# Dividing attention outputs channel by query, with the sums spread by a product, in a fused pair of transformer blocks

## What was changed

In the first block's runs, EVT on TensorE is no longer a transpose: a product of `pick_sum`, a matrix of ones and zeros, with `o_sb` puts each head's sum on the partitions of all its channels, still channels by queries. VectorE takes the reciprocal of the whole bank in place and multiplies `o_sb` by it. The projection reads `o_sb` directly; its weights `o1` and `o2` are loaded by 40 small transfers to the partitions where the channels lie (zeros elsewhere), at places of their own. outT and its copy on ScalarE are gone. The biases get their own semaphore, for which GpSimd waits instead of for all weights. The first three chunks of maxima get their own places for NM, MT and MD, and several numbers of the table change.

```diff
 # the table AT
-    "ln": 5,
+    "ln": 4.5,
-    "norm": 3,
+    "norm": 3.5,
...
-    "rows_cross": 56,
+    "rows_cross": 57,
-    "vctx": 12,
+    "vctx": 12.2,
-    "outT": 6.5,
-    "out": 9.2,
+    "out": 7.2,
-    "outTc": 6.5,
-    "outc": 8.7,
+    "outc": 7.4,
-    "cv": 13.5,
+    "cv": 11.5,
-    "vtext_by": 2,
+    "vtext_by": 2.5,
-    "cam2_4": 23.7,
+    "cam2_4": 22.2,
-    "rows_act": -27,
+    "rows_act": -28.5,
+    "NM_dve_0": 1,
+    "MT_pe_0": 1.4,
+    "MT_act_0": 2,
+    "MD_sp_0": 2.2,
+    "NM_dve_1": 1.6,
+    "MT_pe_1": 4.5,
...
-    "v_0": 9.3,
+    "v_0": 7.8,
-    "qk1_1": 5.4,
+    "qk1_1": 0.4,
-    "vctx_0": 22,
-    "context_0": -32.8,
+    "vctx_0": 23,
+    "context_0": -33,
-    "ident_bf": -21,
+    "ident_bf": -19,
-    "lay_late": -28.5,
+    "lay_late": -28.3,
+    "weights_o": -6,
+    "weights_o_by": 2.5,
-    "mx_early_1": 0,
+    "mx_early_1": 3,
-    "mx_step_2": 1,
+    "mx_step_2": 0.5,
...
 # Plan
+        for i, (n, g) in enumerate((n, g) for n in ("o1", "o2") for g in range(5)):
+            self.sp.append((AT["weights_o"] + AT["weights_o_by"] * i, ("weights_o", n, g)))
...
     def after_self(self, b, end):
-        self.plain(end + AT["outT"], "outT", "self", b)
         self.plain(end + AT["out"], "out", 0, b)
...
-        o_tok = ring("o_tok", 2, [128, TT, D])
+        o_tok = [w_kctx[:, :].rearrange("p (t d) -> p t d", t=TT), sb("o_tok", [128, TT, D])[:, :, :]]
+        pick_sum = sb("pick_sum", [128, 2, 128])
...
 # SyncE
+                elif name == "weights_o":
+                    n, g = args
+                    sp.wait_ge(cleared, max(CLEARED_NO[w_o] for w_o in ("o1", "o2")))
+                    half, place = SELF.o_place[g]
+                    for k in range(GH):
+                        sp.dma_start(wide[n][HW * k + 9 * place:HW * k + 9 * place + 8, half, :], w[n][8 * (GH * g + k):8 * (GH * g + k) + 8, :])\
+                            .then_inc(w_rest, 16)
...
 # TensorE
-                elif name == "outT":
-                    f_name, b = args
-                    bank = bank_for(*step)
-                    pe.wait_ge(*emptied_at("EVT", plan.turn_no[args]))
-                    turn(bank, o_tok[0 if f_name == "self" else 1], TT, 128)
                 elif name == "out":
                     k, b = args
                     all_weights()
                     bank = bank_for(*step)
-                    before = ("outT", ("self", "cross")[k], b)
-                    pe.wait_ge(*emptied_at(*before))
-                    project_tok(bank, oT[oT_no[before] % 2], wide[("o1", "o2")[k]])
+                    turn_w = plan.turn_no[("self", "cross")[k], b]
+                    pe.wait_ge(*emptied_at("EVT", turn_w))
+                    project_tok(bank, o_sb[turn_w % 2][:, :].rearrange("p (c t) -> p c t", c=2), wide[("o1", "o2")[k]])
...
                     pe.wait_ge(o_read, turn_w + 1)
+                    if f.dh == 8:
+                        pe.wait_ge(ident_ready, 1)
+                        for half in range(2):
+                            last = project(bank[:, half * N:(half + 1) * N], pick_sum[:, half, :], o_sb[turn_w % 2][:, half * N:(half + 1) * N],
+                                           start=True, stop=True)
+                        last.then_inc(misc_full, 1)
+                        continue
...
 # VectorE
                     if f.dh == 8:
-                        sets = [(e, sum(1 for place in f.o_place if place[0] == e)) for e in range(2)]
-                        for e, n in sets:
-                            by_set = view[:, :, e, :, 0:9 * n].rearrange("p t k (s c) -> p t k s c", c=9)
-                            last = nc.vector.reciprocal(over[:, :, 12 * e:12 * e + GH * n].rearrange("p t (k s) -> p t k s", s=n), by_set[:, :, :, :, 8])
-                        link(last)
-                        for t in range(nqt):
-                            for e, n in sets:
...
-                                last = nc.vector.tensor_tensor(heads, by_set[:, :, :, 0:8], factor.unsqueeze(3).broadcast_to([128, GH, n, 8]), ALU.mult)
-                        last.then_inc(emptied["D"], 1)
+                        link(nc.vector.reciprocal(bank[:, :], bank[:, :]))
+                        nc.vector.tensor_tensor(o_sb[turn_w % 2][:, :], o_sb[turn_w % 2][:, :], bank[:, :], ALU.mult).then_inc(emptied["D"], 1)
...
 # GpSimd, before the first bias
-                        pool.wait_ge(w_rest, 16 * N_REST)
+                        pool.wait_ge(w_bias, 16 * N_BIAS)
```

More of the change, by code:

```diff
@@ L176 @@
     "fin": 11.7,
-    "rows_act": -27,
+    "rows_act": -28.5,
[5 more added lines that the diff above has]
+    "MT_pe_1": 4.5,
+    "MT_act_1": 3.5,
+    "MD_sp_1": 3.5,
+    "NM_dve_2": 1.6,
+    "MT_pe_2": 2.5,
+    "MT_act_2": 3.5,
+    "MD_sp_2": 3.5,
     "self_0": -40.5,
@@ L208 @@
     "vones_1": -29.8,
-    "kones_0": -61,
+    "kones_0": -61.2,
     "kones_1": -41,
@@ L241 @@
     "warm_3": -57,
-    "warm_4": -38,
+    "warm_4": -33,
     "warm_5": -35,
     "warm_6": -33,
-    "warm_7": -30,
-    "warm_8": -28,
+    "warm_7": -31,
+    "warm_8": -36,
     "warm_9": -25,
@@ L378, in attention @@
                 self.dve.append((at + AT["mx_read"] + 0.3 * (j % f.tiles), ("MX", *key)))
[L379 to L382, removed]
+            own = f"_{c}" if c < len(FIRST_CHUNKS) else ""
+            self.dve.append((end + AT["NM_dve" + own], ("NM", c)))
+            self.pe.append((end + AT["MT_pe" + own], ("MT", c)))
+            self.act.append((end + AT["MT_act" + own], ("MT", c)))
+            self.sp.append((end + AT["MD_sp" + own], ("MD", c)))
     def norm(self, k, b, at):
@@ L438, in after_cross @@
     def after_cross(self, b, end):
-        self.plain(end + AT["outTc"], "outT", "cross", b)
         self.plain(end + AT["outc"], "out", 1, b)
@@ L573, in two_blocks @@
         cakv_scr = [nc.dram_tensor(f"cakv_scr_{b}", [CA, 2 * D], F32, kind="Internal").ap() for b in range(B)]
-        w_first, w_ctx, w_in, w_rest = (sem(n) for n in ("w_first", "w_ctx", "w_in", "w_rest"))
+        w_first, w_ctx, w_in, w_bias, w_rest = (sem(n) for n in ("w_first", "w_ctx", "w_in", "w_bias", "w_rest"))
         laid, laid_ctx, laid_late, cleared = (sem(n) for n in ("laid", "laid_ctx", "laid_late", "cleared"))
@@ L615, in two_blocks @@
         hT_no = {s[1:]: i for i, s in enumerate(s for s in plan.act if s[0] == "lnT" or s[0:2] == ("hi", "xT"))}
-        oT_no = {s: i for i, s in enumerate(s for s in plan.act if s[0] in ("outT", "cam2T", "hsumT"))}
+        oT_no = {s: i for i, s in enumerate(s for s in plan.act if s[0] in ("cam2T", "hsumT"))}
         rows_no = {(f.name, b): i for i, (f, b) in enumerate((f, b) for f, b, _ in runs if f is not CAM)}
@@ L743, in load_rows @@
                 queue.dma_start(k_to[start:start + copies * f.dh, :], k_src).then_inc(done, 16)
-        N_FIRST, N_CTX, N_LATE, N_REST = 1 + 2 + 3, 3 + 2, 4 + 2, 4 + 2 + 3 + 4
+        N_FIRST, N_CTX, N_LATE, N_BIAS, N_REST = 1 + 2 + 3, 3 + 2, 4 + 2, 4, 2 + 1 + 2 * 20 + 4
         LAID, LAID_CTX, LAID_LATE = 4, 3, 2 * 2
@@ L778, in _ @@
                     if args[0] == 0:
-                        sp.wait_ge(cleared, CLEARED_NO["Wout"])
+                        sp.wait_ge(cleared, max(CLEARED_NO[n] for n in ("o1", "o2", "Wout")))
                         for n, src in (("o1", "o1_b"), ("o2", "o2_b"), ("ff2", "ff_b2"), ("out", "b_out")):
-                            sp.dma_start(biases[n][:, :], w[src].rearrange("(o n) -> o n", o=1).broadcast_to([128, D])).then_inc(w_rest, 16)
+                            sp.dma_start(biases[n][:, :], w[src].rearrange("(o n) -> o n", o=1).broadcast_to([128, D])).then_inc(w_bias, 16)
                         for n in ("v2", "Wv"):
                             sp.dma_start(thin[n][0:CD, :], w[n]).then_inc(w_rest, 16)
-                        for n in ("o1", "o2", "Wout"):
-                            sp.dma_start(wide[n][0:HALF, :, :], w[n].rearrange("(c p) n -> p c n", c=2)).then_inc(w_rest, 16)
+                        sp.dma_start(wide["Wout"][0:HALF, :, :], w["Wout"].rearrange("(c p) n -> p c n", c=2)).then_inc(w_rest, 16)
                     else:
@@ L1233, in _ @@
                     nc.scalar.copy(cakv[96:128, :], bank[96:128, 0:2 * D]).then_inc(emptied["A"], 1)
-                elif name in ("outT", "hsumT"):
+                elif name == "hsumT":
                     act.wait_ge(misc_full, m + 1)
@@ L1325, in _ @@
                     dve.wait_ge(w_first, 16 * N_FIRST)
+                    by_tile = ident[:, :].rearrange("p (k r) -> p k r", k=GH)
+                    for half in range(2):
+                        n = sum(1 for place in SELF.o_place if place[0] == half)
+                        to = pick_sum[:, half, :].rearrange("p (k r) -> p k r", k=GH)
+                        nc.vector.tensor_copy(to[:, :, 0:9 * n].rearrange("p k (s c) -> p k s c", c=9),
```

(19 more changed lines are left out.)

## The program it belongs to

```python
def _attn(x, ctx, wq, wk, wv, wo, bo, heads):
    ...
    sim = jnp.einsum('bhid,bhjd->bhij', q, k) * scale
    a = jax.nn.softmax(sim, axis=-1)
    out = jnp.einsum('bhij,bhjd->bhid', a, v)
    out = out.transpose(0, 2, 1, 3).reshape(b, n, heads * dh)
    return out @ wo + bo
h1 = _ln(x, n1_g, n1_b)
x = _attn(h1, h1, q1, k1, v1, o1_w, o1_b, heads) + x
h2 = _ln(x, n2_g, n2_b)
x = _attn(h2, context, q2, k2, v2, o2_w, o2_b, heads) + x
h3 = _ln(x, n3_g, n3_b)
proj = h3 @ ff_w1 + ff_b1
a, g = jnp.split(proj, 2, axis=-1)
ff = a * jax.nn.gelu(g, approximate=False) @ ff_w2 + ff_b2
return ff + x
```

## Where the time went without the edit

| what | before |
|---|---|
| time, median of 3 runs | 858.28 us (857.74 to 859.47) |
| the profiled execution's own time, and its span | 854.92 us, 853.1 us |
| TensorE busy | 771.5 us (90%) |
| VectorE busy | 588.9 us (69%) |
| ScalarE busy | 528.6 us (62%) |
| GpSimd busy | 265.7 us (31%) |
| chain that ended last, by engine | TensorE 66%, VectorE 19%, ScalarE 8%, issue 5% |
| mean granted TensorE clock | 0.977 |

### Profiler output for the unedited kernel

How to read it: one execution, slowest core, us unless ns; L and a number is a source line. 1 busy time by engine, 2 the same in 40 slices (tenths; PEclk the granted TensorE clock), 3 DMA queues, 4 the chain that set the end, 5 groups by cost and what they waited for, 6 DMA issues and landing times.

```text
span 853.1 us, 24589 instructions
## 1 busy us (share of the span) xinstructions
PE 771.5 (90%) x10074; PEld 404.1 (47%) x10074; DVE 588.9 (69%) x1227; ACT 528.6 (62%) x1069; POOL 265.7 (31%) x295
## 2 busy tenths in 40 slices
PE   8779999889898888989999999989899998999996
PEld 6434444444343334444444444445445565555554
DVE  7676776658777776676767676767438657777772
ACT  4236666646555666767676666767766655656654
POOL 6653565652344211131221122131414312111111
PEclk9969999989899999999999999999999999999999
DMA  6552434333334121111111111110333333444410
GB/s 140 147 151 75 131 106 114 80 116 85 99 95 122 38 66 37 36 42 37 37 45 48 49 47 51 37 26 19 86 87 100 92 99 110 130 119 126 134 33 16
DMA packets 65771, 68.40 MB, mean 80 GB/s; under 512 B 16088, under 2 KB 59740, under 8 KB 63932
## 3 DMA queue, kind: packets, MB, share of 16 engines
q1 hardware_dynamic: 64988, 66.04, 28.0%
q10 hardware_dynamic: 672, 0.80, 0.3%
HBM read 46.61 MB, written 19.78 MB: 78 GB/s over the span
## 4 chain that ended last, share of the span: by engine, by line
PE 66%; DVE 19%; ACT 8%; issue 5%; POOL 1%; DMA 0%; ACTq 0%; DVEq 0%; POOLq 0%
PE misc L886 26%; PE o_bank L1138 14%; PE mx_bank L1082 11%; DVE neg_max L1376 10%; PE st_bank L1113 9%; ACT probs L1297 3%; DVE rest L1352 2%; PE misc L897 1%; ACT hT L1192 1%; PE misc L1149 1%; PE misc L1060 1%; PE misc L1061 1%; DVE x_sb L1358 1%; PE misc L1094 1%; DVE ctx_sb L1438 1%
## 5 line engine op out<-in xcount | busy, mean ns | idle before, releaser
L1376 DVE TENSOR_REDUCE neg_max<-mx_bank 128x1 f32<-128x512 f32 (+3 forms) x640 | 412.2, 683 | 166.1 <-PE mx_bank L1082 165.1
L1297 ACT ACTIVATE probs<-st_bank 128x512 f32<-128x512 f32 (+1 forms) x672 | 357.2, 570 | 176.0 <-PE st_bank L1113 174.1
L1082 PE MATMUL mx_bank<-k_rows,q_rows 48*128 48x256 bf16 (+2 forms) x768 | 180.5, 346 | 29.6 <-DVE neg_max L1376 25.5
L1138 PE MATMUL o_bank<-probs,v_rows 128*32 128x256 f32 (+2 forms) x2688 | 177.4, 380 | 1.1 <-ACT probs L1297 1.0
L1113 PE MATMUL st_bank<-q_rows,k_rows 64*128 64x256 bf16 (+1 forms) x1216 | 150.2, 278 | 12.1 <-ACT probs L1297 10.8
L1082 PEld LDWEIGHTS mx_bank<-k_rows,q_rows 48*128 48x128 bf16 (+1 forms) x768 | 49.8, 95 | 122.2 <-DVE neg_max L1376 90.4
L1113 PEld LDWEIGHTS st_bank<-q_rows,k_rows 64*128 64x128 bf16 (+1 forms) x1216 | 58.6, 98 | 101.1 <-issue 49.5
L1138 PEld LDWEIGHTS o_bank<-probs,v_rows 128*32 128x32 f32 (+1 forms) x2688 | 74.9, 111 | 61.3 <-issue 29.0
L886 PE MATMUL misc<-hT,w_ff 128*32 128x256 f32 x1280 | 77.4, 381 | 3.2 <-ACT hT L1192 3.2
L1510 POOL TENSOR_TENSOR ff_buf<-ff_buf 128x1280 f32<-128x1280 f32 x8 | 23.2, 2898 | 120.7 <-DVE ff_buf L1367 120.7
L886 PEld LDWEIGHTS misc<-hT,w_ff 128*32 128x32 f32 x1280 | 39.6, 110 | 31.0 <-ACT hT L1192 5.2
(11 more groups left out here) (132 smaller groups left out, 960.1 us busy)
## 6 DMA issues: line engine op xcount, KB each, us to landing
ctx_scr<-ff_buf SPq DMA_DIRECT2D x16, 384.0 KB, 3.6
k_rows<-ctx_scr SPq DMA_DIRECT2D x16, 240.0 KB
k_rows<-ctx_scr SPq DMA_DIRECT2D x24, 160.0 KB
kc_rows<-xT_scr SPq DMA_DIRECT2D x48, 80.0 KB
k_rows<-ctx_scr SPq DMA_DIRECT2D x8, 480.0 KB
qk_parts<-cakv_scr SPq DMA_DIRECT2D x8, 480.0 KB, 4.1
qk_scr<-qk_parts SPq DMA_DIRECT2D x16, 192.0 KB, 3.0
k_rows<-ctx_scr SPq DMA_DIRECT2D x8, 320.0 KB
```

Source lines behind the costliest of these rows:

```text
L1082: last = nc.tensor.matmul(mx_bank[no % MX_BANKS][0:n_q, r * f.nk:(r + 1) * f.nk], q_of(f, b)[row:row + f.rows, slot, q0:q0 + n_q], k_of(f, ...
L1138: last = nc.tensor.matmul(o_bank[HW * k:HW * (k + 1), half_of * f.nq:(half_of + 1) * f.nq], v_tile(f, b, kt, ks, GH * g + k), probs[0:ks, ...
L1297: nc.scalar.activation(probs[:, u % P_RING, k, 0:2 * f.nq], bank[:, 0:2 * f.nq], ACT.Exp, scale=f.scale).then_inc(exp_done, 1)
L1376: nc.vector.tensor_reduce(neg_max[c % 2][0:f.n_q, col:col + f.per_bank], mx_bank[no % MX_BANKS][0:f.n_q, 0:f.per_bank * f.nk].rearrange("p ...
```

## Forecast, written ahead of the run

TensorE was taken to bound the kernel where the change acts. Over 16 runs, 1.0 us of standing still less 0.3 gained made 11 us slower, the opening about zero: 869 us, range 847 to 884.

## On the chip

Change in run time: +4.9%.

The changed kernel took 900.99 us (median of 4 runs, 899.86 to 901.65) against 858.73 us for the kernel before: 42 us slower, ratio 1.0491 with a 95% interval of 1.0473 to 1.051. The profiled execution has a span of 898.1 us, where the one before had 853.1 (that execution ran 3.8 us under the median of its kernel, so the spans lie 45 us apart and the medians 42).

What follows compares the result with a forecast made beforehand.

Steps and rivals of the forecast that it cites:

- slower as the likeliest side: Whole kernel: chances given were slower 0.57, faster 0.36, the same 0.07.
- The length of the reciprocal: VectorE, each first-block run: 512 elements a partition estimated at 0.15 + 512 x 0.0064 = 3.4 us.
- The gain on TensorE from dropping four transposes: First-block runs: 0.66 + 0.66 - 1.10 = 0.2 us a run, with an issue gap perhaps 0.4; 0.3 entered the sum.
- The step that failed: First-block runs: evacuation grows from about 1.1 to 4.1 us; TensorE stands still about 1 us of the added 3.
- The other side: Long reciprocal takes 0.7 us, evacuation costs as before; 16 x 0.4 us and some opening give 850 us; faster 0.36.
- The opening: The other places in the opening were expected to change the time by about zero.

## Looking back

### Why the prediction missed: the stop was put at a third of the reciprocal, and the clock at nothing

The prediction was 869 us with 884 as its upper bound, and slower as the likeliest side. The kernel took 901 us against 859: the side was right, the size a quarter of what came. The main cause of the measured outcome is VectorE's reciprocal of a whole bank, 128 by 512 elements, sixteen times 3.36 us. Without it the changed kernel took 844.9 us, 56.1 us less; added alone to the kernel before it made 915.6 us, 57.2 us more.

- The length of the reciprocal was forecast from the short ones, 0.15 us and 6.4 ns an element, as 3.4 us. It took 3.36 us. This held.
- The gain on TensorE from dropping four transposes was put at 0.3 us a run, 5 us in all. From the first evacuation to the last (VectorE's emptying of the bank with the sums, once a run) the kernel without the reciprocal took 557.9 us where the kernel before took 564.5, 0.44 us less in each of the fifteen steps. So this term was near, though some of that may come from VectorE's short reciprocals, which are gone too. In a cross period, 46.36 us went to 45.65: 0.35 us less busy time on TensorE, as forecast, and as much again in waiting and gaps, among them a wait of 0.3 us for ScalarE's copy of the transposed outputs, which is gone with the copy. The median of the kernel without the reciprocal was 13.5 us under the kernel before. Of that, 4.0 us lies behind the last evacuation, where the prediction had nothing and the cause stays open, and 3 us comes from the profiled execution of the kernel before, which ran under its median.
- The step that failed: "I expect TensorE to stand still for about 1 us of the added 3 in a run". Between the first and the last evacuation, the reciprocals made TensorE stand still 34.0 us longer, 2.3 us a run, about two thirds of the reciprocal's 3.36 us. In the self runs TensorE stopped for up to 3.3 us at a time, at a place that the prediction had not named: the next product in the bank that was being inverted. Holding that bank was not the root of it. With the bank given back before the division TensorE went two products further, stopped 2.8 us for the banks of the maxima instead, and the kernel took 906.8 us; the copy of 0.69 us a run that this needed may hide a small gain. With two banks for them TensorE gets two fillings of maxima ahead of VectorE and no more.
- What the prediction did not have at all is the clock. Behind a stop of 3.3 us the granted clock was at its lower level, 0.51: two products of 1.07 and 1.05 us took 1.94 and 1.93. Between the first and the last evacuation the same instructions kept TensorE busy 19.0 us longer than without the reciprocal, 1.3 us a run, 16.6 us of it in the self periods. With idle products filling the stop in five of the eight self runs the granted clock of these periods was 1.00, and the kernel took 888.5 us, 12.5 us less; 11.2 us of that lies in the five periods themselves, 2.2 us each. It was still above 884, so the missing clock alone does not explain the miss.
- In the cross runs the forecast was nearer. From the last self to the last cross evacuation they lost 18.5 us in eight steps against the kernel without the reciprocal, 2.3 us each, 2.0 of it standing still. A projection of 1.9 us stands right behind the sums there, so TensorE has work to go on with, and the waits of a steady period come to 0.9 + 0.9 us for the division and for the late maxima. The clock held at 1.00 in these steady periods.
- The other side, that a long reciprocal runs an element a cycle, did not come about. Its time of 850 us is near the 844.9 us that the kernel took with no reciprocal at all.
- The opening was put at zero; it cost 0.7 us up to the first evacuation.

The terms as the traces measured them, over the fifteen steps: 34.0 us of standing still and 19.0 us of longer products, less the gain of 6.6 us, make 46.4 us. With 0.7 us ahead of them and 2.0 us given back behind, the spans differ by 45 us. What stays open is whether the division, cut into pieces between the maxima, would have found VectorE's idle time: no run cut it.

### What to carry to other kernels

A change of layout that spares TensorE a transpose may multiply the elements of an operation that is slow for each element; count a partition's elements before and after, here 40 against 512 for the reciprocal. When two engines feed each other in a fixed order through two banks, ask of a long instruction how many steps the waiting engine can take before it needs the other one, and not only how much idle time the other one has on average. And where TensorE stops for as long as here, 2.8 to 3.3 us, add the products behind the stop at the lower clock.

### What the runs showed of the hardware that was not expected

A single stop of 3.3 us on TensorE, in a period in which it was busy 27.68 of 32.37 us, was followed by products at the lower clock: 1.94 us for one that takes 1.07, at a granted clock of 0.51. Products without use, put into the stop in five of the eight self runs, kept the clock at 1.00 in these periods and made the kernel 12.5 us faster though they add 18.3 us of work. The reciprocal took the same time from either memory: 3363 ns in the accumulation bank, 3353 ns in the copy.
